# Scores in four column strips, the router with its weights stationary, a new order of work, and three experts' low halves on GpSimd

## The diff under test

The scores of one pair of positions are done for both halves of the heads together: the four strips 0, 32, 64 and 96 follow one another, then the next pair; the products come in that order too. The router's weights become the stationary operand (128 columns of a tile that holds them next to `wo`), the 512 tokens stream, and the transposed logits are copied by ScalarE and turned back by four transposes. The low halves of experts 4, 9 and 14 are taken by GpSimd, with a semaphore of their own. The order of all engines' work is laid out anew, in the prologue too (its 68 warming matmuls among it, whose places change). Cut to its core (VectorE's and ScalarE's new orders are left out):

```diff
-        WO = [sb(f"wo_{p}", [P, KH, D], f32r) for p in ("hi", "lo")]
-        WG = sb("wg_hi_lo", [P, KH, 2, E], f32r)
+        WGO = sb("wg_hi_lo_wo_hi", [P, KH, 2 * E + D], f32r)
+        WO = [WGO[:, :, 2 * E:2 * E + D], sb("wo_lo", [P, KH, D], f32r)]
...
-        cwT = sb("cwT", [E, T])
+        cwT = sb("cwT", [2 * E, T])
...
-        hid_lo = sem("hid_lo_ready")
+        hid_lo = [sem("hid_lo_vector"), sem("hid_lo_pool")]
+        LOW_ON_POOL = (4, 9, 14)
...
+        def wait_low(eng, n):
+
+            if n < 0:
+                return
+            b, e = n // X_ALL, n % X_ALL
+            on_pool = sum(1 for u in LOW_ON_POOL if u < e)
+            if e in LOW_ON_POOL:
+                eng.wait_ge(hid_lo[1], b * len(LOW_ON_POOL) + on_pool + 1)
+            else:
+                eng.wait_ge(hid_lo[0], b * (X_ALL - len(LOW_ON_POOL)) + e - on_pool + 1)
+
+        def low_part(eng, ns, blk, e):
+            n = blk * X_ALL + e
+            eng.wait_ge(hid_hi, n + 1)
+            ns.tensor_tensor(hid[1][:, n % R, :], p_sb[:, n % 2, :],
+                             hid[0][:, n % R, :].bitcast(f32), ALU.subtract
+                             ).then_inc(hid_lo[int(e in LOW_ON_POOL)], 1)
+
         def product_on(eng, ns, blk, t):
...
-            lp, ih = t % LP, t // LP
+            lp, ih = t // KH, t % KH
             if lp == 0:
                 eng.wait_ge(qkv_ready, nth(blk, 6, 2 * (ih + 1)))
...
             def period(b):
+                if b + 2 < B:
+                    rstd_of(0, b + 2)
                 if b + 1 < B:
                     sum_of(b + 1, 2)
-                if b + 2 < B:
-                    rstd_of(0, b + 2)
-                if b + 1 < B:
                     sum_of(b + 1, 4)
+                if b < B:
+                    hidden_lo(b, 4)
+                if b + 1 < B:
                     sum_of(b + 1, 5)
                     sum_of(b + 1, 6)
                     rstd_of(1, b + 1)
+                if b < B:
+                    hidden_lo(b, 9)
                 if b + 3 < B:
                     gather(b + 3)
+                if b + 2 < B:
+                    bias_in(b + 2)
+                if b < B:
+                    hidden_lo(b, 14)
                 if b + 1 < B:
                     root_of_sum(b + 1)
                 if b + 2 < B:
                     sum_of(b + 2, 0)
                     sum_of(b + 2, 1)
-                    bias_in(b + 2)
...
-                wait(act, hid_lo, n - 1)
+                wait_low(act, n - 2)
...
+            def logits_out(blk):
+                act.wait_ge(logit_mm, nth(blk, 1, 1))
+                wait(act, cwT_stored, nth(blk, 16, 0))
+                nc.scalar.copy(cwT[:, :], psA[0:2 * E, 0, :]).then_inc(lgT_ready, 1)
+
             def router(blk):
-                act.wait_ge(logit_mm, nth(blk, 1, 1))
+                act.wait_ge(lg_back, nth(blk, 1, 1))
                 wait(act, route_step, nth(blk, ROUTE_STEPS, 0))
                 nc.scalar.copy(lg[:, :, :, :].rearrange("p a b c -> p (a b c)"),
-                               psA[:, 0, 0:TT * 2 * E]).then_inc(lg_ready, 1)
+                               psA[:, 1, 0:TT * 2 * E]).then_inc(lg_ready, 1)
...
-                pe.wait_ge(hid_lo, nth(blk, X_ALL, e + 1))
+                wait_low(pe, blk * X_ALL + e)
...
-            def score(blk, t):
-
-                lp, ih = t % LP, t // LP
-                pe.wait_ge(prod_ready[ih], nth(blk, LP, lp + 1))
-                if t == 0:
+            def score(blk, lp):
+
+                for ih in range(KH):
+                    pe.wait_ge(prod_ready[ih], nth(blk, LP, lp + 1))
+                if lp == 0:
                     if blk == 0:
                         pe.wait_ge(const_step, CONST_SMALL)
                     pe.wait_ge(qkv_ready, nth(blk, 6, 5))
-                for li in range(2):
-                    row = 64 * ih + 32 * li
-                    last = nc.tensor.matmul(psB[row:row + 32, 0, :], head_sum[:, lp, :], ring[:, t % 4, li, :],
-                                            start=(lp == 0), stop=(lp == LP - 1))
-                last.then_inc(score_mm, 1)
+                for ih in range(KH):
+                    for li in range(2):
+                        row = 64 * ih + 32 * li
+                        last = nc.tensor.matmul(psB[row:row + 32, 0, :], head_sum[:, lp, :],
+                                                ring[:, (KH * lp + ih) % 4, li, :],
+                                                start=(lp == 0), stop=(lp == LP - 1))
+                    last.then_inc(score_mm, 1)
...
             def logits(blk):
+
                 pe.wait_ge(xT_lo[1], nth(blk, 1, 1))
                 x = xT2[blk % 2]
+                for kh in range(KH):
+                    for a in range(2):
+                        last = nc.tensor.matmul(psA[:, 0, :], WGO[:, kh, 0:P], x[a][:, kh, :],
+                                                start=(kh == 0 and a == 0), stop=(kh == KH - 1 and a == 1))
+                last.then_inc(logit_mm, 1)
+
+            def logits_back(blk):
+                pe.wait_ge(lgT_ready, nth(blk, 1, 1))
                 for j in range(TT):
-                    for kh in range(KH):
-                        for a in range(2):
-                            last = nc.tensor.matmul(psA[:, 0, j * 2 * E:(j + 1) * 2 * E],
-                                                    x[a][:, kh, j * P:(j + 1) * P],
-                                                    WG[:, kh, :, :].rearrange("p a e -> p (a e)"),
-                                                    start=(kh == 0 and a == 0), stop=(kh == KH - 1 and a == 1))
-                last.then_inc(logit_mm, 1)
+                    last = nc.tensor.transpose(psA[:, 1, j * 2 * E:(j + 1) * 2 * E], cwT[:, j * P:(j + 1) * P],
+                                               ident[0:2 * E, 0:2 * E])
+                last.then_inc(lg_back, 1)
...
                     down(b, 4)
                     up(b, 8)
+                    down(b, 5)
+                if b + 2 < B:
+                    transpose_rows(0, b + 2)
+                if b < B:
                     up(b, 9)
-                if b + 2 < B:
-                    transpose_rows(0, b + 2)
-                if b < B:
                     up(b, 10)
-                    down(b, 5)
                 if b + 1 < B:
                     out_projection(b + 1)
+                if b < B:
+                    down(b, 6)
                 if b + 2 < B:
                     qkv(b + 2, 0)
                 if b < B:
-                    down(b, 6)
                     down(b, 7)
+                if b + 2 < B:
+                    qkv(b + 2, 1)
+                if b < B:
+                    up(b, 11)
+                    up(b, 12)
                     down(b, 8)
                 if b + 2 < B:
-                    qkv(b + 2, 1)
-                if b < B:
-                    up(b, 11)
-                    down(b, 9)
-                    up(b, 12)
+                    qkv(b + 2, 2)
                 if b + 1 < B:
                     transpose_rows(1, b + 1)
-                if b + 2 < B:
-                    qkv(b + 2, 2)
                 if b < B:
                     up(b, 13)
-                    up(b, 14)
-                if b + 1 < B:
-                    logits(b + 1)
-                if b < B:
-                    down(b, 10)
                 if b + 2 < B:
                     qkv(b + 2, 3)
                     qkv(b + 2, 4)
-                if b < B:
-                    up(b, 15)
+                if b + 1 < B:
+                    logits(b + 1)
+                if b < B:
+                    down(b, 9)
+                if b + 1 < B:
+                    logits_back(b + 1)
                 if b + 2 < B:
                     score(b + 2, 0)
                     score(b + 2, 1)
+                if b < B:
+                    up(b, 14)
+                    down(b, 10)
+                    up(b, 15)
+                if b + 2 < B:
+                    qkv(b + 2, 5)
                     score(b + 2, 2)
                     score(b + 2, 3)
                 if b < B:
                     down(b, 11)
                     up(b, 16)
                     down(b, 12)
+                    down(b, 13)
                     up(b, 17)
-                if b + 2 < B:
-                    score(b + 2, 4)
-                    score(b + 2, 5)
-                    score(b + 2, 6)
-                    score(b + 2, 7)
-                if b < B:
-                    down(b, 13)
                 if b + 1 < B:
                     up(b + 1, 0)
-                if b + 2 < B:
-                    qkv(b + 2, 5)
+                if b < B:
+                    down(b, 14)
+                    down(b, 15)
+                if b + 1 < B:
+                    up(b + 1, 1)
+                if b + 2 < B:
+                    spread_probs(b + 2, 0)
                 if b + 1 < B:
                     weights_transpose(b + 1)
                 if b < B:
-                    down(b, 14)
```

(208 more changed lines are left out.)

87 lines of the change are left out of this document (30 added, 57 removed).

## The program it belongs to

```python
h = take(weight, ids)                       # 8 x 1024 tokens, 256 features
h = h + attn(layernorm(h))                  # 16 heads of 16, attention over the 8 rows of one column
h = h + ffn(layernorm(h))
# attn: qkv = x @ Wqkv.T + b; softmax(q.k / 4) over 8 positions; @ v; out projection
# ffn:  scores = sigmoid(x @ Wg.T)          # 16 experts, top 2 of 4 groups, then top 4 experts
#       out = sum_e cw[t, e] * relu(x @ W1[e].T)**2 @ W2[e].T   (all 16 experts, weight 0 where not chosen)
#       out = out + relu(x @ Ws1.T)**2 @ Ws2.T                  (shared: two more slices of 128)
```

## The kernel as it stood

| | before |
|---|---|
| median of 3 runs | 1297.22 us (1296.58 to 1298.7) |
| the profiled execution | 1296.51 us |
| its span | 1294.7 us |
| TensorE busy | 1259.3 us, 97% |
| VectorE busy | 1022.7 us, 79% |
| ScalarE busy | 591.2 us, 46% |
| GpSimd busy | 500.2 us, 39% |
| TensorE on the chain that ended last | 94% of the span |
| from one block's scores to the next block's, in that chain | 77.06 us (616.54 to 693.60) |
| a low half of 128x512 on VectorE (L739) | 732 ns in the mean |
| the first addition of a sum, 128x512, on GpSimd (L308) | 1433 ns in the mean |
| a whole sum on GpSimd (L308, L310, L315) | 1433 + 852 + 483 ns in the mean |

### One profiled run, no edit

How to read it: one execution, slowest core, us unless ns; L and a number is a source line. 1 busy time by engine, 2 the same in 40 slices (tenths; PEclk the granted TensorE clock), 3 DMA queues, 4 the chain that set the end, 5 groups by cost and what they waited for, 6 DMA issues and landing times.

```text
span 1294.7 us, 19965 instructions
## 1 busy us (share of the span) xinstructions
PE 1259.3 (97%) x7556; PEld 1037.6 (80%) x7556; DVE 1022.7 (79%) x1732; ACT 591.2 (46%) x1040; POOL 500.2 (39%) x717
## 2 busy tenths in 40 slices
PE   4798999999999999999999999999999999999998
PEld 3467889797888979788797888979788797888987
DVE  4989787887878789787878878788787878978754
ACT  5234445444554544454353544544355354444443
POOL 6437254161623507253260724416262360705100
PEclk9899999999999999999999999999999999999999
DMA  6002222121321212122121322212122120212131
GB/s 217 1 17 83 66 83 82 35 82 49 99 66 55 94 33 97 52 83 82 34 86 45 100 66 82 71 46 82 50 89 76 51 92 29 94 49 83 66 107 57
DMA packets 34128, 91.66 MB, mean 71 GB/s; under 512 B 4720, under 2 KB 13296, under 8 KB 34032
## 3 DMA queue, kind: packets, MB, share of 16 engines
q1 hardware_dynamic: 30960, 81.99, 19.0%
q0 software_dynamic: 3072, 8.39, 2.5%
HBM read 81.46 MB, written 8.91 MB: 70 GB/s over the span
## 4 chain that ended last, share of the span: by engine, by line
PE 94%; DVE 3%; issue 1%; ACT 1%; POOL 1%; DMA 0%; DVEq 0%; POOLq 0%; SPq 0%
PE psY L1157 32%; PE psH L1142 30%; PE psB L1188 10%; PE psB L1203 9%; PE psA L1233 4%; PE psB L1221 2%; PE psA L1221 2%; PE psA L1245 2%; PE psB L1174 1%; PE psA L1174 1%; DVE ring L771 1%; PE psA L1254 1%; PE psY L1261 0%; DVE stats L754 0%; POOL xin L399 0%
## 5 line engine op out<-in xcount | busy, mean ns | idle before, releaser
L1157 PE MATMUL psY<-w_hi,hid_hi 128*128 128x256 f32 x1152 | 328.5, 285 | 0.0
L1157 PE MATMUL psY<-w_hi,hid_lo 128*128 128x256 f32 x1152 | 324.5, 282 | 0.0
L1157 PE MATMUL psY<-w_lo,hid_hi 128*128 128x256 f32 x1152 | 323.6, 281 | 0.0
L733 DVE SCALAR_TENSOR_TENSOR r_sb<-psH,cwB 128x512 f32<-128x512 f32 x256 | 174.8, 683 | 113.7 <-PE psH L1142 102.9
L533 ACT ACTIVATE hid_hi<-r_sb 128x512 fp32r<-128x512 f32 x288 | 179.8, 624 | 181.4 <-PE psY L1157 181.4
L1157 PEld LDWEIGHTS psY<-w_hi,hid_hi 128*128 128x128 f32 x1152 | 217.3, 189 | 31.4 <-issue 23.5
L1142 PE MATMUL psH<-xT_hi,w_hi 128*128 128x512 f32 x576 | 229.2, 398 | 1.4 <-DVE r_sb L733 1.4
L1142 PE MATMUL psH<-xT_hi,w_lo 128*128 128x512 f32 x576 | 227.4, 395 | 0.0
L1142 PE MATMUL psH<-xT_lo,w_hi 128*128 128x512 f32 x576 | 227.3, 395 | 0.0
L531 ACT ACTIVATE p_sb<-r_sb 128x512 f32<-128x512 f32 x288 | 180.2, 626 | 101.8 <-DVE r_sb L733 94.6
L1157 PEld LDWEIGHTS psY<-w_lo,hid_hi 128*128 128x128 f32 x1152 | 216.9, 188 | 8.1
(11 more groups left out here) (136 smaller groups left out, 1980.6 us busy)
## 6 DMA issues: line engine op xcount, KB each, us to landing
cwB<-cw_dram SPq DMA_DIRECT2D x128, 512.0 KB, 3.9
out<-h SPq DMA_DIRECT2D x32, 256.0 KB, 3.2
xin<-table,idx POOLq DMA_INDIRECT x64
ring<-w_t SPq DMA_DIRECT2D x4, 256.0 KB, 5.3
h<-w_t SPq DMA_DIRECT2D x2, 512.0 KB, 8.5
ring<-w_t SPq DMA_DIRECT2D x1, 512.0 KB, 5.9
p_sb<-w_t SPq DMA_DIRECT2D x2, 256.0 KB
cwB<-w_t SPq DMA_DIRECT2D x1, 512.0 KB
```

Source lines behind the costliest of these rows:

```text
L733: nc.vector.scalar_tensor_tensor(r_sb[:, n % 2, :], psH[:, n % 2, :], 0.0, cwB[:, (r // QN) % 2, r % QN, :], ALU.max, ALU.mult).then_inc(w ...
L1157: last = nc.tensor.matmul(psY[:, j // 2, (j % 2) * D:(j % 2 + 1) * D], hid[a][:, e % R, j * P:(j + 1) * P], W2[b][:, e, :], start=(e == 0 ...
```

## Forecast, written ahead of the run

The prediction took TensorE to bound the steady part. From 1297.2 us it took 50 us for the scores and 5 us for the logits, giving 1242 us; it predicted 1243 us, between 1233 and 1260.

## On the chip

Faster: a run takes 3.7% less time than it did.

| | before | after |
|---|---|---|
| median | 1296.9 us (1296.24 to 1298.7) | 1249.62 us (1247.73 to 1250.02) |
| span of the profiled execution | 1294.7 us | 1247.6 us |

The ratio is 0.963, 95% interval 0.9614 to 0.9647: 47 us, or 3.7%, faster.

The account below looks back on a forecast made before the run.

Parts of the forecast that it names:

- what a block sheds on TensorE goes straight off the end: Steady part: TensorE is busy in all 73 us of the stretch, so its savings per 77.06 us block shorten the run directly.
- the two halves of the heads pass side by side: Score matmuls: pairing steps of both halves halves 7.1 us, saving 3.56 us a block, 50 us over 14 blocks.
- the logits save 0.3 us a block: Router logits on TensorE: 1.4 us instead of 1.7 us a block, 5 us over the blocks.
- the low halves on GpSimd buy order, not time: Low halves taken from VectorE, 0.73 us each, about 1.4 us on GpSimd: they relieve an engine with slack, saving no time.
- the prologue may bring a few us and new waits take as much: Prologue's shorter scores and new order may gain a few us; new waits may cost as much; nothing in the sum.
- the strongest way to slower: GpSimd's queue: low halves behind sum chains, three 1.5 us delays in 15 periods, 68 us, near 1310 us; chance of slower 0.04.

## Afterwards

### Why the prediction was right, and what it missed

The main cause of the measured 47 us is that the score matmuls now fill four column strips of TensorE side by side instead of two. The same 16 records take 1.85 us instead of 3.56, twice per block, while TensorE is the engine without a pause. With the changed kernel put back on two strips and nothing else touched, it took 1297.6 us, 1.0003 times the kernel before (0.9994 to 1.0013).

- That what a block sheds on TensorE goes straight off the end. Right: 13 periods went from 77.07 to 73.14 us, TensorE 100% busy in both.
- That the two halves of the heads pass side by side, so that a block's scores halve, 3.56 us less. Right in mechanism and nearly in size: 3.42 us in the trace, 3.37 by the kernel put back on two strips. It was read from one stretch of the old prologue, where a step of one half happens to follow a step of the other. The Trainium skill ("TensorE: Matmul & The Clock Gate", Part 3, "Measured speedup vs the span model") lists a measured speedup of 2.38 times for three column tiles. The trace agrees in kind: from two strips to four it gives 3.56 / 1.85 = 1.92 times.
- That the logits save 0.3 us a block. Too little: 1.29 instead of 1.69 us, and the first expert matmuls behind them take 0.10 us less, 0.5 us in all. With the router put back alone the kernel took 1258.5 us, 8.8 more; 1.8 of these are its last period, in which the granted clock stood at 0.60 for 4 us. Over 14 periods the scores give 2 us less than summed and the logits 2 us more, so it is in part luck that their sum comes out.
- That the low halves on GpSimd buy order, not time, since VectorE has slack. Right for the sum: scores and logits make 3.92 of the 3.93 us by which a period shrank, so the move adds nothing to the gain. The reason given fails: put back on VectorE, next to their neighbours in the new order, the kernel took 1257.6 us, 8.0 more. TensorE waits for one of them in each period, and the period is 0.47 us longer. Slack over a period, 61 of 73 us busy, says nothing about the few us before a given matmul. How much of the 8 us another place on VectorE would spare was not tried.
- That the prologue may bring a few us and new waits take as much, so that together they are nothing. This is the mis-sized term. It is a loss: the first period begins 7.0 us later (108.06 against 101.09), and the last period is 2.0 us longer, since TensorE waits 2.1 us in it for the last block's layer norm and its transposed rows. These 9 us explain why 55 us were summed and 47 came. The periods alone gave 56 (5.0 in the first, 51.1 in the other 13).
- That the strongest way to slower is GpSimd's order. It did not come: TensorE waited 0.5 us for GpSimd's low halves in the whole run.

What makes the prologue longer is open. The first products start 4.3 us later than before (30.78 against 26.50 us). With three places of the order set back the first of them started at 26.82 us, but the eighth ended only 1.1 us earlier than in the changed kernel, and the first period still began at 109.08 us, at 1249.4 us in all; so what the late start costs stays open too. A later part is read from the trace, and was not tried: from the first step of the router's choice to its last, VectorE took 9.9 us before and 15.3 after. Between those steps now stand a product of the second block, its whole softmax and the low half of its probabilities, an expert's low half and one of the weights; before, only the softmax's end stood there. First the kernel before, then the changed one, VectorE's timeline:

```profile
87.69 0.23 DVE L790 TENSOR_TENSOR lgt<-lg 128x64 f32<-128x64 f32 x1 [1.01 <-ACT lg L593]
...
97.36 0.23 DVE L847 SCALAR_TENSOR_TENSOR cw<-cw,w_rec 128x64 f32<-128x64 f32 x1 [1.01 <-POOL w_rec L436]
```

```profile
90.86 1.48 DVE L823 TENSOR_TENSOR lgt<-lg 128x64 f32<-128x64 f32 x1 [1.84 <-ACT lg L629]
...
105.95 0.22 DVE L880 SCALAR_TENSOR_TENSOR cw<-cw,w_rec 128x64 f32<-128x64 f32 x1
```

The four strips alone are not enough. With the four-strip scores in the old order (the second product moved behind four router steps) the kernel took 1322.3 us, 25 more than before: TensorE waited 3.0 us per block for products, and the clock fell behind the wait in nearly every period. Its prologue was 7.7 us longer than before as well, with the granted clock at 0.50 from 81.8 to 92.0 us, so the longer prologue need not come from the new order; doing both halves of the heads together may bring it, which was not tried apart. Its last period was as before, so the 2 us at the end go with the new order. In the middle the new order has the products there in time; whether another form of the old order could do the same was not tried.

### What to carry to other kernels

Where the engine that bounds a kernel is full, look for matmuls that fill only some of its column strips, and for a place in the trace where two of them already stand side by side by accident: it gives a price for the steady part before the change is made. Before counting on it, ask whether their operands are all there at that moment. A steady period is easy to sum, but a new order is paid for in the prologue and in the last period, where nothing fills the gaps, so give those a term of their own.

### What the runs showed of the hardware beyond that

A wait of about 3 us of TensorE cost more than itself. In the run with the four-strip scores in the old order the granted clock fell behind that wait to 0.59 in the mean of 4 us, and periods with the fall took 78.35 us against 76.79 us for the one without it: some 1.6 us more. An early start can be lost without the clock: with a first product 4.0 us earlier the eighth ended 1.1 us earlier, at a granted clock of 1.00 up to there, since VectorE waited 1.57 us for ScalarE between the first and the second, and the last seven took 10.24 us, where the changed kernel did all eight in 10.19.
